# Attention weights of a graph layer built with the sending node on the partitions

## What was changed

In all rounds but the last the attention weights are built with j (the sending node) on the partitions, so that they enter the last product as they are. VectorE turns the score columns of `WhX` in 32x32 blocks, small transfers write them to DRAM as rows, and two tiles are made: `prob` (mask with j on the partitions) and `others` (mask with i on the partitions, in the buffer of `hT`). Transfers on SyncE lay the mask into them; transfers on GpSimd's queue add the row of `s1` (or `s2`) to it, broadcast to all partitions. VectorE takes the maxima of `others`, adds `s1` and applies the slope, turns them, and they go through DRAM to a broadcast tile that replaces `others`. VectorE then adds `s2` to `prob`, applies the slope and subtracts the tile of the maxima; ScalarE takes the exponentials of 512 columns at once. The items `S` and `PT` exist in the last round alone. The orders `START`, `LOOP`, `END` and their turns are new lists; they have items for the transfers, and the loads and stores of SyncE are items too.

```diff
+        mask = sb("mask", [P, P])
+        maskT = sb("maskT", [P, P])
-            S.top = sb("top_" + c, [P, GB])
+            S.top = sb("top_" + c, [P, QUARTER])
+            S.others = S.hT
+            S.most = sb("most_" + c, [P, GB])
+            S.turned = sb("turned_" + c, [P, QUARTER])
...
+        def spreads(g):
+            return g < ROUNDS - 1
...
             elif kind == "out":
-                wait_emptied(pe, S, block("PT.1" if hi > BB else "PT.0"))
+                if spreads(g):
+                    pe.wait_ge(S.exp_ready, g * 2 + (2 if hi > BB else 1))
+                else:
+                    wait_emptied(pe, S, block("PT.1" if hi > BB else "PT.0"))
+                weights = S.prob if spreads(g) else S.PT
...
             elif kind == "exp":
+                if spreads(g):
+                    act.wait_ge(S.lowered, g * 2 + k + 1)
+                    nc.scalar.activation(half(S.prob, k), half(S.prob, k), ACT.Exp).then_inc(S.exp_ready, 1)
+                    return
...
+            elif kind == "turn":
+                wait_emptied(dve, S, S.block["W.2", 2, g])
+                if k == 1:
+                    dve.wait_ge(S.top_ready, 2 * g + 2)
+                    nc.vector.transpose(S.turned[:, :], S.top[:, :]).then_inc(S.turned_tops, 1)
+                    return
+                nc.vector.transpose(S.turned[:, :], S.WhX[:, :, 0:QUARTER // GB]).then_inc(S.turned_ready, 1)
             elif kind == "add":
+                if spreads(g):
+                    dve.wait_ge(S.rows_in, (g + 1) * 16)
+                    nc.vector.tensor_tensor(s, s, second, ALU.add).then_inc(S.scored, 1)
...
             elif kind == "top":
+                if spreads(g):
+                    dve.wait_ge(S.others_in, (g + 1) * 16)
+                    nc.vector.tensor_reduce(S.most[:, c], by_batch(s, BB), AX.X, ALU.max).then_inc(S.most_ready, 1)
+                    dve.wait_ge(S.most_ready, g * 2 + k + 1)
+                    nc.vector.tensor_tensor(S.most[:, c], S.most[:, c], S.WhX[:, c, S1], ALU.add)\
+                        .then_inc(S.sum_ready, 1)
+                    dve.wait_ge(S.sum_ready, g * 2 + k + 1)
+                    nc.vector.scalar_tensor_tensor(S.top[:, c], S.most[:, c], ALPHA, S.most[:, c], ALU.mult, ALU.max)\
+                        .then_inc(S.top_ready, 1)
+                    return
...
+            elif kind == "sub":
+                s = half(S.prob, k)
+                dve.wait_ge(S.tops_in, (g + 1) * 16)
+                dve.wait_ge(S.leaky_ready, g * 2 + k + 1)
+                nc.vector.tensor_tensor(s, s, half(S.others, k), ALU.subtract).then_inc(S.lowered, 1)
...
+            elif kind == "mask" and k in (0, 2):
+                pool.wait_ge(S.rows_out, (g + 1) * 128)
+                rows, score, prefilled, came = ((S.others, S2, S.others_masked, S.others_in) if k == 0 else
+                                                (S.prob, S1, S.masked, S.rows_in))
+                pool.wait_ge(prefilled, (g + 1) * 16)
+                nc.gpsimd.dma_start(rows[:, :], score_rows[S.s, score].rearrange("b t -> (b t)").unsqueeze(0)
+                                    .to_broadcast([P, COLS]), accum_op=ALU.add).then_inc(came, 16)
...
+        def spread_rows(sp, S, g):
+            to, there = score_rows[S.s], S.rows_out
+            if g == 0:
+                sp.wait_ge(mask_ready, 3)
+            wait_emptied(sp, S, S.block["V.1", 1, g])
+            sp.dma_start(by_batch(S.prob[:, :]), maskT[:, :].unsqueeze(1).to_broadcast([P, GB, P]))\
+                .then_inc(S.masked, 16)
+            sp.wait_ge(S.turned_ready, g + 1)
+            sp.dma_start(by_batch(S.others[:, :]), mask[:, :].unsqueeze(1).to_broadcast([P, GB, P]))\
+                .then_inc(S.others_masked, 16)
+            for n in (S1, S2):
+                for r in range(0, P, QUARTER):
+                    sp.dma_start(to[n, :, r:r + QUARTER], S.turned[r + n:r + QUARTER:QUARTER // GB, :])\
+                        .then_inc(there, 16)
+
+        def spread_tops(sp, S, g):
+            to, there = score_rows[S.s, 2], S.tops_out
+            sp.wait_ge(S.turned_tops, g + 1)
+            for r in range(0, P, QUARTER):
+                sp.dma_start(to[:, r:r + QUARTER], S.turned[r:r + GB, :]).then_inc(there, 16)
+            sp.wait_ge(there, (g + 1) * 64)
+            sp.dma_start(S.others[:, :], to.rearrange("b t -> (b t)").unsqueeze(0).to_broadcast([P, COLS]))\
+                .then_inc(S.tops_in, 16)
```

More of the change, by code:

```diff
@@ L24 @@
 BB = BANK // P
+QUARTER = 32
 GATES = 4
@@ L67 @@
 START = {
[L68 to L83, removed]
+    "A": """n.0 n.1 n.2 n.3 n.4 n.5 n.6 n.8 U.0 H.0 n.7 n.9 U.1 M.0 H.1 load.0+1 R.0 r.0 M.1 g.0 R.1 r.1 i.0 t.0 o.0
+        w.0 h.0 g.1 l.0 n.0+1 i.1 o.1 t.1 w.1 h.1 l.1 g.2 n.1+1 n.2+1 i.2 o.2 n.4+1 t.2 n.3+1 x.3 w.2 n.5+1 h.2
+        l.2 n.6+1 g.3 f.3 q.3 i.3 c.3 o.3 t.3 w.3 h.3 l.3 n.7+1 g.4 o.4 n.8+1 i.4 t.4 w.4 h.4 l.4 x.5 q.5 g.5
+        f.5 i.5 c.5 t.5 o.5 w.5 h.5 l.5 x.6 g.6 q.6 f.6 i.6 c.6 n.9+1 t.6 o.6 w.6 h.6 l.6 g.7 o.7 i.7 t.7 w.7
+        h.7 l.7 x.8 g.8 q.8 f.8 o.8 i.8 x.9 c.8 t.8 w.8 h.8 l.8 g.9 q.9 f.9 i.9 c.9 t.9 o.9 x.10 w.9 h.9 l.9
+        g.10 q.10 f.10 i.10 o.10 c.10 load.0+2 t.10 w.10 T.0 T.1 res.0+1""".split(),
@@ new lines @@
+    "B": """n.0 n.1 n.4 bias.0 n.2 n.6 n.3 n.8 bias.1 n.5 n.7 n.9 U.0 H.0 bias.4 bias.2 split.1 U.1 M.0 H.1 split.2
+        load.0+1 n.0+1 bias.3 R.0 r.0 n.1+1 M.1 split.3 n.4+1 g.0 i.0 n.2+1 R.1 o.0 n.3+1 t.0 n.6+1 r.1 w.0
+        n.5+1 split.4 g.1 h.0 o.1 i.1 t.1 n.8+1 w.1 n.7+1 h.1 l.0 l.1 g.2 o.2 i.2 t.2 w.2 h.2 x.3 n.9+1 l.2 g.3
+        f.3 q.3 i.3 c.3 o.3 U.0+1 t.3 w.3 U.1+1 h.3 l.3 load.0+2 g.4 o.4 i.4 t.4 H.0+1 w.4 h.4 l.4 x.5 g.5 o.5
+        q.5 f.5 i.5 c.5 t.5 w.5 h.5 l.5 x.6 q.6 g.6 o.6 f.6 i.6 c.6 t.6 w.6 h.6 l.6 H.1+1 g.7 o.7 i.7 M.0+1 t.7
+        w.7 h.7 l.7 x.8 g.8 f.8 q.8 i.8 c.8 o.8 M.1+1 t.8 w.8 h.8 l.8 x.9 g.9 o.9 q.9 f.9 i.9 c.9 t.9 w.9 h.9
+        l.9 x.10 g.10 o.10 f.10 q.10 i.10 c.10 t.10 R.0+1 w.10 r.0+1 T.0 m.0 T.1 R.1+1 g.0+1 r.1+1 g.1+1 i.0+1
+        m.1 t.0+1 m.4 m.2 m.6 i.1+1 o.0+1 t.1+1 w.0+1 res.0+1 o.1+1 w.1+1 h.0+1 h.1+1 l.0+1 l.1+1 m.8 g.2+1
+        o.2+1 i.2+1 m.3 m.5 t.2+1 w.2+1 V.0 m.7 h.2+1 l.2+1 x.3+1 m.9 g.3+1 q.3+1 f.3+1 V.1 i.3+1 o.3+1 W.0
+        c.3+1 t.3+1 W.1 w.3+1 h.3+1 l.3+1 g.4+1 W.2 o.4+1 x.5+1 turn.0 i.4+1 t.4+1 w.4+1 rows.0""".split(),
@@ L84 @@
 }
 LOOP = {
[L86 to L101, removed]
+    "A": """U.0 U.1 m.0-1 m.1-1 m.4-1 H.0 m.2-1 m.3-1 m.6-1 M.0 m.8-1 H.1 R.0 r.0 M.1 g.0 m.5-1 R.1 o.0 r.1 i.0 g.1
+        t.0 m.7-1 i.1 V.0-1 w.0 t.1 h.0 o.1 w.1 W.0-1 l.0 m.9-1 h.1 l.1 g.2 o.2 n.0+1 V.1-1 i.2 t.2 x.3 w.2
+        n.1+1 h.2 l.2 g.3 q.3 f.3 W.1-1 i.3 W.2-1 c.3 n.4+1 t.3 o.3 turn.0-1 w.3 h.3 l.3 rows.0-1 g.4 o.4 n.2+1
+        n.3+1 i.4 n.6+1 t.4 mask.0-1 w.4 n.5+1 x.5 h.4 l.4 g.5 q.5 f.5 i.5 n.7+1 c.5 o.5 t.5 w.5 x.6 mask.1-1
+        mask.2-1 h.5 l.5 top.0-1 g.6 f.6 q.6 top.1-1 o.6 i.6 c.6 t.6 w.6 h.6 l.6 g.7 turn.1-1 o.7 i.7 t.7
+        add.0-1 w.7 x.8 h.7 mask.3-1 l.7 tops.0-1 g.8 q.8 o.8 add.1-1 x.9 f.8 leaky.0-1 i.8 leaky.1-1 c.8 t.8
+        w.8 h.8 l.8 q.9 sub.0-1 g.9 o.9 f.9 i.9 c.9 t.9 exp.0-1 w.9 h.9 l.9 sub.1-1 x.10 g.10 q.10 f.10 exp.1-1
+        i.10 c.10 o.10 out.0-1 t.10 w.10 n.8+1 out.1-1 out.2-1 T.0 T.1 n.9+1 store.0-1 res.0+1 load.0+2""".split(),
@@ new lines @@
+    "B": """h.4 l.4 g.5 mask.0-1 n.0+1 n.1+1 q.5 f.5 o.5 mask.2-1 i.5 c.5 t.5 x.6 w.5 h.5 l.5 n.2+1 n.3+1 g.6 f.6
+        n.4+1 q.6 i.6 c.6 t.6 o.6 w.6 h.6 l.6 g.7 o.7 top.0-1 i.7 top.1-1 t.7 w.7 turn.1-1 h.7 n.5+1 l.7 x.8 q.8
+        g.8 o.8 x.9 f.8 i.8 c.8 t.8 add.0-1 add.1-1 n.6+1 w.8 h.8 tops.0-1 l.8 leaky.0-1 mask.3-1 n.8+1 g.9
+        sub.0-1 leaky.1-1 q.9 exp.0-1 o.9 n.7+1 f.9 sub.1-1 i.9 c.9 exp.1-1 U.0+1 t.9 w.9 out.0-1 h.9 x.10 n.9+1
+        l.9 o.10 q.10 g.10 f.10 i.10 out.1-1 c.10 H.0+1 t.10 out.2-1 w.10 U.1+1 T.0 T.1 m.0 m.1 H.1+1 M.0+1
+        res.0+1 m.2 M.1+1 R.0+1 r.0+1 R.1+1 mask.1-1 r.1+1 g.0+1 m.4 store.0-1 g.1+1 m.3 i.0+1 i.1+1 t.0+1 m.6
+        m.5 o.0+1 t.1+1 m.7 o.1+1 w.0+1 w.1+1 h.0+1 h.1+1 l.0+1 l.1+1 m.8 g.2+1 o.2+1 load.0+2 i.2+1 x.3+1 t.2+1
+        m.9 w.2+1 h.2+1 l.2+1 g.3+1 f.3+1 q.3+1 i.3+1 c.3+1 o.3+1 V.0 t.3+1 w.3+1 V.1 h.3+1 W.0 W.1 l.3+1 W.2
+        turn.0 g.4+1 rows.0 i.4+1 o.4+1 t.4+1 x.5+1 w.4+1""".split(),
@@ L102 @@
 }
 END = {
[L104 to L117, removed]
-}
@@ L119 @@
[L119 to L126, removed]
@@ L127 @@
-END_TURNS = ("BABBAAAAAABAABBAABBBAAABAABAAABBBBBABAAAABAAABABAAAAABBBBBBABABAABBBAAABBAAABBABABBBAAAAABABABAABAAA"
-             "BAABABBAABAABBBAABBBABAAAAAABBAAABBBABABAABAAAAAABAAABBAAABAAABBAAAABABAAAABABBAAAABAAABAAAAABBABAAA"
-             "AAAABAAAABBAABABBAAAABBAAAAAAAABBBBABBAAAAABBAABAABABAAABBBBAABABABAAABABABAAAA")
+    "A": """m.0-1 m.1-1 U.0 m.4-1 U.1 H.0 m.2-1 m.6-1 m.3-1 m.5-1 M.0 m.8-1 m.7-1 H.1 R.0 V.0-1 r.0 M.1 m.9-1 g.0
+        R.1 r.1 i.0 o.0 g.1 i.1 t.0 w.0 o.1 t.1 W.0-1 h.0 w.1 V.1-1 W.1-1 h.1 l.0 W.2-1 l.1 turn.0-1 g.2
```

(115 more changed lines are left out.)

39 lines of the change are left out of this document (7 added, 32 removed).

## The program it belongs to

```python
h = maximum(layernorm(x), 0)
x = x + L0(h, adj)                      # two graph products, then LSTMs over windows of 1, 2, 3, 4 nodes
h = maximum(layernorm(x), 0)
Wh = einsum('bnf,fo->bno', h, W)
s1, s2 = Wh @ a1, Wh @ a2
e = s1[:, :, None] + s2[:, None, :]     # [batch, i, j]
e = where(e >= 0, e, 0.2 * e)
e = where(adj[None] == 0, -inf, e)
attention = softmax(e, axis=-1)         # over j
x = x + einsum('bij,bjo->bio', attention, Wh)
```

## Baseline

| what | value |
|---|---|
| median of 3 runs | 751.81 us (751.58 to 752.22) |
| the profiled execution: its own time, its span | 753.02 us, 751.2 us |
| TensorE (PE) busy | 732.1 us, 97% of the span |
| VectorE (DVE) busy | 646.0 us, 86% |
| ScalarE (ACT) busy | 603.9 us, 80% |
| GpSimd (POOL) busy | 126.4 us, 17% |
| the chain that ended last | PE 91%, DVE 4%, ACT 2% |
| granted TensorE clock | 0.998 of full speed |
| DMA | 28.38 MB, mean 38 GB/s |
| a 512 KB load or store, from issue to landing | 3.6 to 6.0 us |

### Profiler output for the unedited kernel

The page is one execution under the profiler, slowest core; times in us unless marked ns, Lnnn a source line. Parts: engine busy times, 40 slices in busy tenths (PEclk is TensorE's granted clock), DMA queues, the critical chain, the costliest instruction groups (busy, mean ns, idle before and its releaser), DMA issues.

```text
span 751.2 us, 14184 instructions
## 1 busy us (share of the span) xinstructions
PE 732.1 (97%) x4918; PEld 668.9 (89%) x4918; DVE 646.0 (86%) x1806; ACT 603.9 (80%) x1365; POOL 126.4 (17%) x266
## 2 busy tenths in 40 slices
...
DMA packets 51094, 28.38 MB, mean 38 GB/s; under 512 B 976, under 2 KB 50512, under 8 KB 51024
## 3 DMA queue, kind: packets, MB, share of 16 engines
...
## 4 chain that ended last, share of the span: by engine, by line
PE 91%; DVE 4%; ACT 2%; DMA 1%; issue 1%; POOL 1%; SPq 0%; POOLq 0%; DVEq 0%; ACTq 0%
PE ps_b L477 7%; PE ps_b L489 7%; PE ps_b L478 7%; PE ps_a L489 7%; PE ps_a L477 7%; PE ps_a L478 7%; PE ps_a L416 4%; PE ps_b L502 4%; PE ps_b L503 4%; PE ps_b L510 4%; PE ps_a L510 4%; PE ps_a L502 3%; PE ps_a L503 3%; PE ps_b L416 3%; PE ps_a L522 2%; PE ps_a L449 2%
## 5 line engine op out<-in xcount | busy, mean ns | idle before, releaser
L593 ACT ACTIVATE gates_a<-ps_a,bias 128x256 f32<-128x256 f32 (+2 forms) x312 | 157.3, 566 | 41.7 <-PE ps_a L510 37.3
L593 ACT ACTIVATE gates_b<-ps_b,bias 128x256 f32<-128x256 f32 (+2 forms) x312 | 161.3, 567 | 35.3 <-PE ps_b L510 28.1
L477 PE MATMUL ps_a<-h_hi_a,W_hi 128*128 128x256 f32 (+2 forms) x312 | 105.8, 352 | 0.0
L477 PE MATMUL ps_b<-h_hi_b,W_hi 128*128 128x256 f32 (+2 forms) x312 | 103.7, 345 | 0.1
L478 PE MATMUL ps_a<-h_hi_a,W_lo 128*128 128x256 f32 (+2 forms) x312 | 98.8, 329 | 0.0
L478 PE MATMUL ps_b<-h_hi_b,W_lo 128*128 128x256 f32 (+2 forms) x312 | 98.7, 329 | 0.0
L489 PE MATMUL ps_a<-h_lo_a,W_hi 128*128 128x256 f32 (+2 forms) x312 | 73.3, 331 | 0.0
L489 PE MATMUL ps_b<-h_lo_b,W_hi 128*128 128x256 f32 (+2 forms) x312 | 72.9, 330 | 0.0
L803 POOL TENSOR_SCALAR neg_mean_b<-mv_b 128x4 f32<-128x4 f32 x32 | 10.8, 336 | 356.6 <-DVE mv_b L646 356.4
L502 PE MATMUL ps_b<-t_hi_b,W_hi 128*128 128x256 f32 (+2 forms) x192 | 65.4, 347 | 0.0
L477 PEld LDWEIGHTS ps_a<-h_hi_a,W_hi 128*128 128x128 f32 x312 | 58.9, 189 | 6.4 <-ACT gates_a L593 1.4
...
## 6 DMA issues: line engine op xcount, KB each, us to landing
...
```

The costliest lines, as they stand in the source:

```text
L477: mm(ps, W_hi[:, p - 1, 0, c], x_hi, start=True, stop=False)
L593: nc.scalar.activation(S.gate[scratch(k)][:, gate, 0:w], S.ps[b.bank][:, 0:w], ACT.Tanh, bias=bias[:, c:c + 1], scale=1.0 if gate == G els ...
```

## A guess before measuring

TensorE was taken to bound the kernel before, VectorE at 97% busy the changed one. A round of about 88.8 us gains 7 x 2.7 = 19 us from 751.8 us: forecast 732 us, range 709 to 760 us.

## On the chip

New time over old: 0.977, so faster.

| | before | after |
|---|---|---|
| median, runs of one chip | 752.01 us (751.58 to 753.29) | 734.71 us (734.49 to 735.41) |
| ratio, 95% interval | | 0.977 (0.976 to 0.978) |
| span of the profiled execution | 751.2 us | 732.4 us |
| one round in the middle of the run | 89.97 us | 86.38 us |
| VectorE busy in such a round | 79.5 us | 82.85 us |

What follows compares the result with a forecast made beforehand.

Steps and rivals of the forecast that it cites:

- The step that TensorE sets the pace before: Mid-run, kernel before: TensorE busy for all of each 85 us, VectorE for 89%; work leaving TensorE counts in full until another engine fills.
- The relief of TensorE: Seven of eight rounds: score building and weight transposition leave TensorE, 3.2 us a stream, 6.4 us of 91.5 us a round.
- VectorE passes TensorE and becomes the limit: Changed rounds: VectorE gets 4.7 us, from 81.4 to 86.1 us; 97% busy makes a round 88.8 us, gain 7 x 2.7 us.
- The floor by TensorE: Whole kernel, if TensorE alone set the time: 85.1 us a round, 751.8 - 7 x 6.4 = 707 us.
- The transfers as the way to a slower kernel: Score transfers in series end late, VectorE stands, TensorE starves: 3.5 us per stream and round, 49 us, 763 us; slower 0.21.

## Looking back

### Why the forecast time was right and one of its steps wrong

**The main cause.** The kernel is 17.3 us faster because TensorE, whose work sets the length of a round, has less of it: the building of the scores and the transposition of the weights are gone from seven of eight rounds, and the item order was laid anew so that this relief can be had. In the middle of the run a round went from 89.97 to 86.38 us; five such rounds give 18 us. TensorE still sets the round after. In four of five middle rounds of the changed kernel every piece of the chain of waits is TensorE's, and with 3.5 us of transpositions added to each of seven rounds it took 758.11 us, 23.4 us more, and 89.8 us a round, what a round took before the change. So neither the new order nor anything else in the change shortens a middle round while TensorE has nearly all of its old work.

**The step that TensorE sets the pace before.** Right. In the middle rounds of the kernel before every piece of the chain of waits is TensorE's, 91% over the whole run with its start and end.

**The relief of TensorE, forecast as 6.4 us a round.** Mis-sized: it is 4.4 us. The forecast divided the busy time of a group of matmuls by its count and got 0.15 us for a transposition and 0.38 us for a mask product. The chain of waits, where TensorE's instructions follow each other without a gap, charges 0.11 and 0.22 us. So busy time over count is not what an instruction costs in the pipeline, as the text ahead of the forecast had it: the 32 transpositions added to each of seven rounds cost 23.4 us, 0.10 us each.

**Where the 31 us of relief went.** Of the 7 x 4.4 = 31 us, the five middle rounds gave 18 of 22 us. The stretch ahead of them gained 3.0 of 4.4 us, and the last stretch, from the seventh round to the end, got 2.1 us longer (130.6 to 132.7 us) instead of 4.4 us shorter. That last stretch took 133.1 us with all new transfers left out, 132.4 us with VectorE's subtraction left out, and 127.9 us with the relief alone in the old order. So neither the transfers nor the subtraction made it longer; the new list of items for the end is the likeliest cause, which no run shows by itself.

**VectorE passes TensorE and becomes the limit.** This is the step that failed. The forecast put 4.7 us a round on VectorE, took it as the new limit at 97% busy, and drew the gain of 2.7 us a round from it. VectorE is in fact busy for 82.85 of 86.38 us, 96%, with 3.3 us more a round than before, but that is not what the round waits for. With the subtraction taken from VectorE, two instructions of 0.68 us for each stream and round (19 us by their durations, 13 us of busy time), the changed kernel took 734.87 us against 734.71 us. A high share of busy time was taken for a limit.

**Why the number came out all the same.** By luck: two errors met. The floor by TensorE was set too low (707 us, where 4.4 us a round give 721 us), and a limit was added that does not bind. What stands between 721 us and the measured 734.71 us is mostly outside the middle rounds: by the spans of the profiled runs 4 us were not had in those, 1.4 us ahead of them and 6.5 us in the last stretch. VectorE's subtraction is no part of it: the kernel without it took 734.87 us.

**A second limit stands right behind the first.** With three of every four transpositions of two other items left out (2.7 us a round less on TensorE) the changed kernel took 734.42 us, as long as with them. With VectorE's subtraction gone as well it took 731.61 us and 85.8 us a round. In both runs the chain of a middle round leaves TensorE twice, for 8.6 us together, and goes through dependent steps of ScalarE and VectorE, most of them of the LSTM. So the changed kernel's order has a path of handing over, TensorE to ScalarE to VectorE, and it is at most half a microsecond a round shorter than TensorE's own work.

**What busy time can tell.** The Trainium skill, in "Perfetto Trace Analysis", section "Identifying the Most-Contended Engine", holds that matmul busy time is a poor measure of headroom and that the busy share of the weight loads, beside the share of peak arithmetic, is to be used in its place. This case agrees as far as TensorE goes: it shows busy for all of a round in both kernels, while its weight loads fell from 82.9 to 78.9 us, 4.0 us, near the 3.6 us that the round lost. Between engines the shares did not tell the limit: VectorE's 96% of a round stood above the 91% of the weight loads, and VectorE was not what the round waited for.

**The transfers as the way to a slower kernel.** The forecast's rival was that the new transfers end too late and hold VectorE up for 3.5 us for each stream and round. They are hidden but for 2 us: without any of them the changed kernel took 732.58 us, and VectorE was seen to wait for one only once, for 0.7 us. The 2 us lie in the first rounds, where the chain runs through one such transfer.

**The order, which the forecast left out of its sum.** It matters most among the things not priced. With TensorE relieved in the same way but the old order kept, and none of the new VectorE work or transfers, the kernel took 746.80 us, a gain of 5 us. The changed kernel gains 17.3 us with more work on VectorE. That the difference is the order's is the likeliest reading. It is not shown alone: the changed kernel also has exponentials of 512 columns where that run has four of 128, and the new method was not run in the old order, nor the old method in the new one.
